# Four PSUM banks for the maxima, denominators in the exps' ring, reciprocals by way of DRAM

### What does this kernel compute?

```python
q, k, v = split(W_qkv @ x)                  # 8 heads, 16 or 32 channels each, 1024 tokens
scores = einsum('bhcq,bhck->bhqk', q, k) * scale
attn = softmax(scores, axis=-1)             # max over k, exp, divide by the sum over k
out = einsum('bhqk,bhck->bhcq', attn, v)
x = x + W_proj @ out + b_proj
```

### What was edited?

Ring A gets a fourth bank, which is M: in layer 0 from maximum 9 on, in layers 1 and 2 from maximum 45 on, when the projections have left M. For this, the first two denominators of layers 1 and 2 go to a bank of ring B, in turn with the exps' scores and the transposed maxima; the third stays in M and waits until all maxima are read. ScalarE copies the first two out at steps 49 and 81 instead of 54 and 86, and waits for the previous fold instead of the previous spread. The inverted denominators are written to DRAM (8 KB) instead of four rows of `den_sb`, and spread from there. The PSUM banks change places. The diff, cut to its core:

```diff
 UNITS_L = BLOCKS * HEADS_B
 STEPS = UNITS_L * TILES
 LEAD = 16
-A_RING = 3
+A_RING = 4
+A_FOUR = (9, 45, 45)
 B_RING = 3
 PAIRS = TILES // 2
 E_SLOTS = 34
...
         at_stack = q_stack[0:L3_STACK, 1, 0:C]
 
 
-        S = ctx.enter_context(nc.psum_tensor("S", [P, 6, HALF], F32))
-        A = S[:, 0:A_RING, :]
-        B = S[:, A_RING:A_RING + B_RING, :]
-        PV = ctx.enter_context(nc.psum_tensor("PV", [P, HALF], F32))
-        M = ctx.enter_context(nc.psum_tensor("M", [P, HALF], F32))
+        banks = ctx.enter_context(nc.psum_tensor("banks", [P, 8, HALF], F32))
+        S, M, PV = banks[:, 0:6, :], banks[:, 6, :], banks[:, 7, :]
+        B = banks[:, 0:B_RING, :]
+        A = banks[:, B_RING:B_RING + A_RING, :]
 
 
         B_PROJ, GAM, BET = [(0, 1), (12, 13), (24, 25)], [(2, 3), (14, 15), (26, 27)], [(4, 5), (16, 17), (28, 29)]
...
         def unit_sum_count(l, j, t):
             return DVE_SUMS_L * l + (TILES - 1) * (j - POOL_UNITS) + t
 
-        RING_L = STEPS + UNITS_L
-
-        def ring_of_rows(j):
-            return j + max(rows_step(j), 0)
-
-        def ring_of_scores(s):
-            return s + sum(rows_step(j) <= s for j in range(UNITS_L))
-
-        IN_RING = {ring_of_rows(j): ("rows", j) for j in range(UNITS_L)}
-        IN_RING.update({ring_of_scores(s): ("scores", s) for s in range(STEPS)})
+        DENS_IN_RING = (0, BLOCKS - 2, BLOCKS - 2)
+
+        def ring_of_rows(l, j):
+            at = rows_step(j)
+            return j + max(at, 0) + sum(d < at for d in DEN_STEPS[:DENS_IN_RING[l]])
+
+        def ring_of_scores(l, s):
+            return s + sum(rows_step(j) <= s for j in range(UNITS_L)) + sum(d < s for d in DEN_STEPS[:DENS_IN_RING[l]])
+
+        def ring_of_den(l, b):
+            return ring_of_scores(l, DEN_STEPS[b]) + 1
+
+        def den_bank(l, b):
+            return B[:, ring_of_den(l, b) % B_RING, :] if b < DENS_IN_RING[l] else M
+
+        IN_RING = []
+        for l in range(LAYERS):
+            IN_RING.append({ring_of_rows(l, j): ("rows", j) for j in range(UNITS_L)})
+            IN_RING[l].update({ring_of_scores(l, s): ("scores", s) for s in range(STEPS)})
+            IN_RING[l].update({ring_of_den(l, b): ("den", b) for b in range(DENS_IN_RING[l])})
+
+        def maxima_plan(l):
+            plan, last = [], {}
+            for i in range(STEPS):
+                bank = i % 3 if i < A_FOUR[l] else (i - A_FOUR[l] + 3) % A_RING
+                plan.append((bank, last.get(bank)))
+                last[bank] = i
+            return plan
+
+        A_PLAN = [maxima_plan(l) for l in range(LAYERS)]
 
         PV_OUTS = BLOCKS - 1
         DEN_OUTS = BLOCKS - 1
...
             return S[:, pair, :].rearrange("p (t c) -> p t c", c=C) if pair < 2 else S[:, 2 * pair - 2:2 * pair, 0:C]
 
         QUARTER = HALF // 2
+
+        rec_rows = nc.dram_tensor("rec_rows", (P, PER_ROW), F32, kind="Internal").ap()
 
         block = ctx.enter_context(nc.Block())
 
...
             def reciprocal_rows(l, b):
 
                 sp.wait_ge(recs_folded, FOLDED * l + b + 1)
-                sp.dma_start(den_sb[0:P:DP, :].rearrange("u (d n) -> u d n", n=PER_ROW), rec_out[:, :]).then_inc(recs_rows, 16)
+                sp.wait_ge(recs_spread, 16 * (FOLDED * l + b))
+                sp.dma_start(rec_rows, rec_out[:, :]).then_inc(recs_rows, 16)
 
             def spread_reciprocals(l, b):
 
...
                 sp.wait_ge(att_ready, FOLDED * l + b)
                 sp.wait_ge(att_tail, 2 * l)
                 sp.dma_start(rec_sb[:, :],
-                             den_sb[0:P:DP, :].rearrange("u (o n) -> u o n", o=1)
+                             rec_rows.rearrange("(u o d) n -> u o (d n)", u=HEADS_B, o=1)
                              .to_broadcast([HEADS_B, DP, HALF])).then_inc(recs_spread, 16)
 
             for l in range(LAYERS):
...
                 act.wait_ge(rows_done, m + 1)
                 if m >= 2:
                     act.wait_ge(shift_dma[m % 2], 16 * (m // 2))
-                act.activation(mHL[:, m % 2, :], B[0:8, ring_of_rows(j) % B_RING, 0:P], ACT.Copy).then_inc(rows_out, 1)
+                act.activation(mHL[:, m % 2, :], B[0:8, ring_of_rows(l, j) % B_RING, 0:P], ACT.Copy).then_inc(rows_out, 1)
 
             def probabilities(l, s):
                 v = STEPS * l + s
...
                     b, k = (freed - 1) // PAIRS, (freed - 1) % PAIRS
                     act.wait_ge(sum_ready, sum_count(l, HEADS_B * (b + 1) - 1, k))
                 act.wait_ge(b_done, v + 1)
-                act.activation(E[:, slot, :], B[:, ring_of_scores(s) % B_RING, :], ACT.Exp,
+                act.activation(E[:, slot, :], B[:, ring_of_scores(l, s) % B_RING, :], ACT.Exp,
                                scale=1.0 if l == 0 else float(HEAD_DIM[l]) ** -0.5).then_inc(e_ready, 1)
 
             def numerators_out(l, b):
...
             def denominators_out(l, b):
 
                 act.wait_ge(den_done, den_groups(l, b))
-                act.wait_ge(recs_spread, 16 * (FOLDED * l + b))
-                act.activation(den_sb[:, :], M[:, :], ACT.Copy).then_inc(den_out, 1)
+                act.wait_ge(dens_folded, 16 * (FOLDED * l + b))
+                act.activation(den_sb[:, :], den_bank(l, b), ACT.Copy).then_inc(den_out, 1)
 
             NUMERATORS_AT = [{57: 0, 89: 1, 118 if l else 113: 2} for l in range(LAYERS)]
-            DENOMINATORS_AT = [{}] + 2 * [{54: 0, 86: 1, 113: 2}]
+            DENOMINATORS_AT = [{}] + 2 * [{DEN_STEPS[0]: 0, DEN_STEPS[1]: 1, 113: 2}]
 
             for l in range(LAYERS):
                 if l == 0:
...
                 if r == 0 and m >= 2:
                     dve.wait_ge(max_split, 3 * (m - 1))
                 t, half = maxima_tile(i)
-                dve.tensor_reduce(max8[:, m % 2, 2 * t + half:2 * t + half + 1], A[:, n % A_RING, :], AX.X,
+                dve.tensor_reduce(max8[:, m % 2, 2 * t + half:2 * t + half + 1], A[:, A_PLAN[l][i][0], :], AX.X,
                                   ALU.max).then_inc(a_used, 1)
                 if r == TILES - 1:
                     dve.wait_ge(a_used, n + 1)
...
             def scores_for_max(l, i):
                 j, r = i // TILES, i % TILES
                 _, _, g, f, h = unit_of(j)
-                n, slot = STEPS * l + i, slot_of(h)
+                slot = slot_of(h)
                 if r == 0:
                     pe.wait_ge(stack_dma[h], stack_count(l))
                     if f and g == 0:
...
                         pe.wait_ge(pos_late[h - SLOTS], 16 * POS_ROWS)
                 if i == HEADS_B:
                     pe.wait_ge(half_dma, half_count(l))
-                if n >= A_RING:
-                    pe.wait_ge(a_used, n - A_RING + 1)
+                bank, reader = A_PLAN[l][i]
+                if reader is not None:
+                    pe.wait_ge(a_used, STEPS * l + reader + 1)
+                if i == A_FOUR[l]:
+                    if l == 0:
+                        pe.wait_ge(v_out, v_count(l, 5))
+                    else:
+                        pe.wait_ge(split_ready, qk_count(l, 11))
                 t, half = maxima_tile(i)
                 q0, k0 = HALF * f + P * t, HALF * half
-                pe.matmul(A[:, n % A_RING, :], q_stack[0:SHIFT_ROW, slot, q0:q0 + P],
+                pe.matmul(A[:, bank, :], q_stack[0:SHIFT_ROW, slot, q0:q0 + P],
                           k_stack[0:SHIFT_ROW, slot, k0:k0 + HALF], start=True, stop=True).then_inc(a_done, 1)
 
             def ring_free(l, i):
 
-                if l == 0 and i < B_RING:
+                if i < B_RING:
                     return
-                l, i = (l, i - B_RING) if i >= B_RING else (l - 1, i - B_RING + RING_L)
-                kind, at = IN_RING[i]
-                if kind == "rows":
+                kind, at = IN_RING[l][i - B_RING]
+                if kind == "den":
+                    pe.wait_ge(den_out, den_count(l, at))
+                elif kind == "rows":
                     pe.wait_ge(rows_out, UNITS_L * l + at + 1)
                 else:
                     pe.wait_ge(e_ready, STEPS * l + at + 1)
...
             def transpose_max(l, j):
                 m = UNITS_L * l + j
                 pe.wait_ge(max_split, 3 * (m + 1))
-                ring_free(l, ring_of_rows(j))
-                pe.transpose(B[0:8, ring_of_rows(j) % B_RING, 0:P], maxHL[:, m % 2, 1:3, :].rearrange("p a t -> p (a t)").bitcast(F32),
+                ring_free(l, ring_of_rows(l, j))
+                pe.transpose(B[0:8, ring_of_rows(l, j) % B_RING, 0:P], maxHL[:, m % 2, 1:3, :].rearrange("p a t -> p (a t)").bitcast(F32),
                              ident[:, :]).then_inc(rows_done, 1)
 
             def scores(l, s):
...
                 m, slot = UNITS_L * l + j, slot_of(h)
                 if t == 0:
                     pe.wait_ge(shift_dma[m % 2], 16 * (m // 2 + 1))
-                ring_free(l, ring_of_scores(s))
-                pe.matmul(B[:, ring_of_scores(s) % B_RING, :], k_stack[:, slot, P * t:P * (t + 1)],
```

(13 more changed lines are left out.)

### What did one profiled run look like?

The page is one execution under the profiler, slowest core; times in us unless marked ns, Lnnn a source line. Parts: engine busy times, 40 slices in busy tenths (PEclk is TensorE's granted clock), DMA queues, the critical chain, the costliest instruction groups (busy, mean ns, idle before and its releaser), DMA issues.

```text
span 483.3 us, 7009 instructions
## 1 busy us (share of the span) xinstructions
PE 453.1 (94%) x2210; PEld 239.1 (49%) x2210; DVE 362.8 (75%) x748; ACT 263.4 (54%) x515; POOL 214.4 (44%) x195
## 2 busy tenths in 40 slices
PE   8989999999896999999999799989999999979996
PEld 6544445553266575445444233657544544423463
DVE  7699888884777599987878356669997787817673
ACT  3238777775703237776757462224786677745032
POOL 8300031238010007897979811002799898960100
PEclk9979999999896999999999889999999999989999
DMA  5330544103300264679853520045388953551002
GB/s 154 56 64 21 156 69 125 22 8 62 61 6 1 60 147 100 154 155 195 189 105 57 104 48 21 1 109 126 72 176 166 191 102 70 98 100 26 0 1 87
DMA packets 20368, 41.87 MB, mean 87 GB/s; under 512 B 7170, under 2 KB 8458, under 8 KB 20076
## 3 DMA queue, kind: packets, MB, share of 16 engines
q1 hardware_dynamic: 15036, 25.41, 22.3%
q0 software_dynamic: 5152, 16.00, 17.9%
q10 hardware_dynamic: 144, 0.02, 0.0%
HBM read 5.94 MB, written 1.05 MB: 14 GB/s over the span
## 4 chain that ended last, share of the span: by engine, by line
PE 64%; DVE 10%; POOL 10%; DMA 4%; issue 4%; SPq 3%; ACT 3%; ACTq 0%; POOLq 0%; DVEq 0%
PE PV L1016 14%; PE S L977 13%; PE S L1005 13%; POOL SUMS L523 9%; DVE max L732 6%; DMA SUMS<-SUMS 3%; PE PV L929 3%; PE S L1140 3%; PE M L1029 3%; SPq L338 2%; PE PV L955 2%; PE S L1174 2%; PE M L955 2%; PE S L955 1%; SPq L331 1%
## 5 line engine op out<-in xcount | busy, mean ns | idle before, releaser
L732 DVE TENSOR_REDUCE max<-S 128x1 f32<-128x512 f32 x384 | 239.3, 683 | 39.7 <-PE S L977 38.7
L587 ACT ACTIVATE E<-S 128x512 f32<-128x512 f32 x384 | 206.5, 609 | 58.9 <-PE S L1005 53.3
L523 POOL TENSOR_TENSOR SUMS<-E 128x512 f32<-128x512 f32 x120 | 158.4, 1449 | 106.4 <-ACT E L587 102.0
L977 PE MATMUL S<-k_stack,q_stack 126*128 126x512 f32 x384 | 171.2, 460 | 5.8 <-DMA k_stack<-kL 3.4
L1005 PE MATMUL S<-q_stack,k_stack 128*128 128x512 f32 x384 | 156.0, 418 | 5.7 <-ACT E L587 5.2
L977 PEld LDWEIGHTS S<-k_stack,q_stack 126*128 126x128 f32 x384 | 72.9, 191 | 64.7 <-DVE max L732 35.4
L1005 PEld LDWEIGHTS S<-q_stack,k_stack 128*128 128x128 f32 x384 | 73.3, 193 | 38.3 <-ACT E L587 22.0
L1016 PE MATMUL PV<-E,V 128*32 128x512 f32 x768 | 92.0, 599 | 0.0
L1016 PEld LDWEIGHTS PV<-E,V 128*32 128x32 f32 x768 | 20.7, 110 | 46.9 <-issue 26.0
L498 POOL TENSOR_TENSOR att<-pv_sb,rec_sb 128x512 f32<-128x512 f32 x9 | 12.4, 1378 | 63.0 <-DMA rec_sb<-den_sb 63.0
L576 ACT ACTIVATE mHL<-S 8x128 fp32r<-8x128 f32 x48 | 12.7, 264 | 50.2 <-PE S L995 50.2
(11 more groups left out here) (175 smaller groups left out, 342.2 us busy)
## 6 DMA issues: line engine op xcount, KB each, us to landing
SUMS<-SUMS POOLq DMA_DIRECT2D x30, 512.0 KB, 5.7
k_stack<-kH SPq DMA_DIRECT2D x28, 128.0 KB, 2.3
q_stack<-qH SPq DMA_DIRECT2D x40, 64.0 KB, 2.0
rec_sb<-den_sb SPq DMA_DIRECT2D x9, 256.0 KB
q_stack<-qH SPq DMA_DIRECT2D x16, 128.0 KB, 2.8
k_stack<-kL SPq DMA_DIRECT2D x14, 128.0 KB, 4.1
k_stack<-kH SPq DMA_DIRECT2D x22, 64.0 KB, 2.3
q_stack<-qL SPq DMA_DIRECT2D x20, 64.0 KB, 2.0
```

The source lines that it names most:

```text
L523: pool.tensor_tensor(SUMS[:, slot, :], E[:, E_PLAN[s][0], :], E[:, E_PLAN[s + 1][0], :], ALU.add).then_inc(sum_ready, 1)
L587: act.activation(E[:, slot, :], B[:, ring_of_scores(s) % B_RING, :], ACT.Exp, scale=1.0 if l == 0 else float(HEAD_DIM[l]) ** -0.5).then_in ...
L732: dve.tensor_reduce(max8[:, m % 2, 2 * t + half:2 * t + half + 1], A[:, n % A_RING, :], AX.X, ALU.max).then_inc(a_used, 1)
L977: pe.matmul(A[:, n % A_RING, :], q_stack[0:SHIFT_ROW, slot, q0:q0 + P], k_stack[0:SHIFT_ROW, slot, k0:k0 + HALF], start=True, stop=True).t ...
```

### How long did it take before?

| | before |
|---|---|
| profiled execution | 485.04 us, span 483.3 us |
| granted TensorE clock, mean | 0.968 |
| TensorE matmuls busy | 453.1 us (94%) |
| VectorE busy | 362.8 us (75%) |
| ScalarE busy | 263.4 us (54%) |
| GpSimd busy | 214.4 us (44%) |
| VectorE maxima, line 732 | 384 instructions, 683 ns on average |
| weight loads of line 977 (scores for the maxima) waiting for VectorE | 35.4 us |
| GpSimd's sums, line 523 | 120 instructions, 158.4 us |
| transfer `rec_sb<-den_sb` | 9 of 256 KB |

### What did the forecast say?

TensorE was taken to set the pace at first, GpSimd's sums from the middle of layers 1 and 2. Gains of 3.5 + 4.5 + 3 = 11 us, taken as 10, gave 472.2 us, range 467.5 to 478 us.

### What happened to the run time?

The kernel now needs 2.6% less time.

The changed kernel takes 470.89 us (median of 4 runs, 467.6 to 471.02) against 482.51 us for the kernel before (4 runs, 482.12 to 483.1): a ratio of 0.9742, 95% interval 0.9698 to 0.9786. The prediction was 472.2 us.

A forecast was written before the change was run, and what follows sets the result against it.

The forecast's parts named there:

- the second half: Layers 1 and 2: gain from GpSimd's idle time, about 4.5 us in layer 1 and about 3 us in layer 2.
- Layer 0: Layer 0: a fourth bank ends TensorE's 0.4 us wait after each burst of values; nine bursts make 3.5 us.
- The step that failed: Layers 1 and 2: GpSimd sums without pause, about 6.2 us a unit; third denominators wait for its eleventh unit's transfer.
- GpSimd's idle time before it normalises after unit 9: Layers 1 and 2: GpSimd waits 2.84 and 1.07 us for spread reciprocals; through DRAM, copied out earlier, they come in time.
- 4.5 and 3 us: Gains forecast for layers 1 and 2, from GpSimd's idle time: about 4.5 us and about 3 us.
- a faster TensorE: Layer 1: a faster TensorE shortens GpSimd's 1.92 us of idle time before the sum at 227.93.
- Some will be lost to new waits: Whole kernel: of the 11 us summed gain some goes to new waits, so 10 is taken.
- The earlier copy of the denominators: Layers 1 and 2: denominators copied out four to five steps earlier help the reciprocals arrive in time.
- The way to a slower kernel: Four ring turns each stall ScalarE and TensorE (1.85 + 0.6 us), DRAM delays GpSimd; near 484 us; slower 0.03.

The follow-up runs named there:

- the banks alone: The changed kernel with the reciprocals' rows in four partitions of an SBUF tile of their own instead of in DRAM; 477.20 us, ratio 0.9869.

### Why was the prediction right, and where it was not?

- **The total was right, 472.2 us forecast and 470.89 measured.** The main cause is twofold, about half and half. A fourth bank for the maxima takes away TensorE's waits for VectorE (weight loads for the maxima waited 35.4 us for it before, 11.9 after): with it, the denominators in the exps' ring and the reciprocals still spread from partitions 0, 32, 64 and 96, the kernel took 477.2 us instead of 482.9. The spread of the reciprocals no longer holds up the transfer of the sums: with the way through DRAM alone it took 477.6 us. That the total came out so near is in part luck, as the forecast had the second half from another cause (below).
- **Layer 0 was right.** The forecast was that the 0.4 us of waiting after each burst of values goes, 3.5 us in all. Measured: 5.82 us from burst to burst instead of 6.20, and the tenth burst 3.4 us earlier (107.89 and 104.48 us). Only 2.8 us of this lie in the nine intervals, two of which stayed at 6.2 us; the first burst already came 0.6 us earlier.
- **The step that failed is what sets the third denominators of layers 1 and 2.** These matmuls (step 111) need the sums of unit 11, counted from 0. The forecast took GpSimd's pace for what sets their start, and the transfer issued at 270.87 us for unit 11's; that one was unit 12's. Unit 11's was issued at 264.66 us and landed 10.7 us later, beside the spread issued at 263.33 us; in the changed kernel it took 7.8 us, and 5.5 us with the old spread issued later. TensorE waited 2.81 us for it in layer 1 and 2.42 in layer 2, and then ran the burst at a granted clock of 0.50, 3.64 us instead of 1.92. With the spread's four rows on other partitions, or in DRAM, or with the spread issued later, there was no such wait; with four banks and the rows left on the old partitions it was back, 2.68 us in layer 1. GpSimd's idle time before it normalises after unit 9 did go, as forecast (2.84 and 1.07 us to none), with the way through DRAM alone too, but it is not what TensorE stood waiting for.
- **So layers 1 and 2 were mis-sized.** Forecast were 4.5 and 3 us, measured 4.9 and 4.9 in the profiled executions. Up to the third denominators the way through DRAM alone gives 2.8 and 2.4 us and the banks alone 1.5 and 1.4 us. The forecast counted a faster TensorE there only as less idle time of GpSimd (1.92 us before a sum of layer 1, now 0.65). What holds the fourth bank's gain down is in part another wait, TensorE's for the stacks of the next head (0.38 and 1.04 us in layer 1 of the changed kernel):

```profile
223.21 0.50 PE L1006 MATMUL banks<-k_stack,q_stack 126*128 126x512 f32 x1 [0.38 <-DMA k_stack<-kL]
...
230.35 0.50 PE L1006 MATMUL banks<-k_stack,q_stack 126*128 126x512 f32 x1 [1.04 <-DMA k_stack<-kL]
```

- **"Some will be lost to new waits" was right, without naming the place.** The stretch from the third denominators to the projection is as long as before in layer 2 (21.6 us both times), though it now begins with a burst at full clock. VectorE's adds of the last two units now start just when GpSimd starts to normalise. In the timelines before and after:

```profile
433.56 0.69 DVE L761 TENSOR_TENSOR SUMS<-E 128x512 f32<-128x512 f32 x1 [10.20 <-ACT E L587]
```

```profile
417.72 2.26 DVE L784 TENSOR_TENSOR SUMS<-E 128x512 f32<-128x512 f32 x1 [5.95 <-ACT E L610]
...
417.84 1.58 POOL L521 TENSOR_TENSOR att<-pv_sb,rec_sb 128x512 f32<-128x512 f32 x1
```

  The same add takes 2.26 us instead of 0.69, as if GpSimd's 1.58 us were put on top, and TensorE waits 1.64 us for the last one. With DRAM alone and with three banks the two meet as well, and the add takes 1.73 to 1.75 us; with the banks alone and with the spread issued later they don't meet, and it takes 0.69. The Trainium skill, SBUF — State Buffer, section "Who interferes with whom", has it that a VectorE instruction with two SBUF inputs and a GpSimd instruction that reads SBUF exclude each other; both instructions here are of that kind, and the trace agrees (the add alone 0.69, beside GpSimd's 2.26 us).
- **The earlier copy of the denominators was taken for a help and was none that the runs can tell.** With three banks, the denominators in the exps' ring and the way through DRAM the kernel took 476.6 us (ratio 0.9886, 0.9843 to 0.9928), with the way through DRAM alone 477.6 (0.9899, 0.9870 to 0.9929).
- **The way to a slower kernel did not come.** It was that denominators in the exps' ring stall ScalarE and TensorE, and that DRAM makes GpSimd wait longer. ScalarE waits 2.3 us per layer for these denominators, which cost no time that the runs can tell (the two times just above), and GpSimd never waits for a reciprocal in the middle of layers 1 and 2.

### What carries over to other kernels?

When an engine waits for a transfer, look at how long that transfer took from its issue and what else was under way, before you blame the engine that issued it; here one spread of 256 KB read from four badly placed partitions stretched another engine's transfer to 10.7 us, which took 5.5 with the spread moved away. Count a short wait of TensorE with the half-speed burst behind it: in the profiled execution 2.8 us of waiting cost 4.5. And after such a wait is gone, look which engines now meet: an add of VectorE that used to miss GpSimd's instruction took 2.26 us beside it instead of 0.69.

### What did the runs show of the hardware?

- A spread of four rows to 128 partitions (256 KB) took 7.0 us from issue to use with its rows on partitions 0, 32, 64 and 96, 4.6 us on 0, 4, 8 and 12, and 4.7 us from DRAM. The Trainium skill, SBUF — State Buffer, section "Door 1: The DMA port swizzle", puts the first four on two DMA ports and gives each of the others one of its own; an estimate from that section's 27.2 GB/s a port and the roughly 2 us of fixed cost in the page's section "The DMA setup-cost knee" is 6.8 us for two ports, and the measured 7.0 agrees.
- Before the change, TensorE's granted clock around step 111 of layer 1 was 1.00, then 0.88 in the 3.5 us that held the wait of 2.81 us, and 0.50 in the 4.5 us behind it.
- An accumulating transfer of 512 KB took 5.5 us to land with no spread beside it, 7.3 beside a spread from partitions 0, 4, 8 and 12, 7.8 beside one from DRAM, and 10.7 and 11.3 (layer 1 before the change, and with the banks alone) beside one from partitions 0, 32, 64 and 96.
- Moving that spread behind unit 11's sums removed the wait at step 111 and still made the kernel 7.7 us slower (490.55 against 482.86 us): ScalarE stood 6.4 us in each of layers 1 and 2, since its source could not be overwritten before it was read.
